# Attention kernel on one core: one projection of Q and K instead of two, rotation by half-row exchange, casts moved into the next head

## The chip, the core and the metric

The kernel runs on one core of a Trainium2 chip. A core has five engines that run side by side, each through its own list of instructions in order: TensorE (matmuls, written PE in the profile, its weight loads PEld), VectorE (DVE), ScalarE (ACT), GpSimd (POOL) and SyncE (SP, here the issuer of all DMA transfers). They wait for each other through semaphores. TensorE writes into PSUM, eight banks of 128 rows by 512 float32 numbers; all else lies in SBUF. The metric is device time in microseconds (us), from launch to the last write.

## The reference, cut to what matters

A transformer block over 2048 positions of width 128: normalised input, attention with 16 heads of 64, then a mixture of 8 experts. The part that the change touches:

```
q, k, v = jnp.split(qkv, 3, axis=-1)
sin, cos = _rope_sin_cos(s, dh)
q = q * cos + _rotate_half(q) * sin      # rotate_half([x1, x2]) = [-x2, x1]
k = k * cos + _rotate_half(k) * sin
scores = jnp.einsum('bhqd,bhkd->bhqk', q, k) / jnp.sqrt(jnp.float32(f))
scores = scores + alibi[None]
scores = jnp.where(causal == 0, -1000000000.0, scores)
weights = jax.nn.softmax(scores, axis=-1)
attn = jnp.einsum('bhqk,bhkd->bhqd', weights, v)
```

## The kernel before

**Precision.** Each large product is made of three matmuls, on a high part and a low part of both operands (high x high, low x high, high x low), so every operand is cast to a high part and the rest is kept as a low part.

**Three stages.** Setup (normalisation, V for all heads, projection of heads 0 and 1), the head loop, and the experts, which the change doesn't touch but for one buffer.

**The head loop.** `slots` runs slot -1 to slot 15. In slot h each engine goes through `NPAIR` = 18 steps, called pairs. A pair is two strips of scores, a strip being up to 512 queries against 128 keys, in the causal triangle (36 strips). In slot h, four heads are in work at once:

- head h is attended: `score` (TensorE) three pairs ahead (`SCORE_LEAD`), `exponentiate` (ScalarE, twice: once to float16, L751, once to float32, L752) two pairs ahead, `weights_low` (L375: the difference of the two, on GpSimd or VectorE by the table `LOW_BY`) one pair ahead, `weigh` (TensorE) in its pair. After the last strip of a block of 512 queries, `normalise` (VectorE).
- head h+1 gets its row maxima: 34 banks of scores in `max_bank` (TensorE, L941) in pairs 1 to 12, each reduced by VectorE (L523). In pair 13 the maxima are turned (L952), negated by VectorE (L534) and sent by SyncE into a row of `Qx` (L1249).
- head h+2 is placed: when all of head h is scored, SyncE (`place`, L1223 and L1230) copies its rotated Q and K, high and low parts, from `qk_parts` to the operands `Kx`, `Qx` (semaphore `s_kx`, needed by the maxima), `Kl` and `Ql` (`s_kq`, needed by the scores), in copies of 64 rows of 8 KB.
- head h+3 is projected: in pairs 13 to 16, for each of 4 blocks of 512 positions, `project` (L917 to L919) makes two banks, one of Q and K, one of the same with the two halves of each swapped, since the weights `wqk` hold both (256 columns). VectorE (`rope`, L503) multiplies the first by cos into `qk`, the second by sin into `rope_sin`; GpSimd adds the two (`sum_block`, L846); ScalarE casts the high part a pair later (`high`, L739), VectorE takes the low part a pair after that (`low_block`, L513). `HIGH_AT` and `LOW_AT` hold these pairs: 14 to 17, and 15 to 17.

The maxima, the turn and the projection share a ring of three PSUM banks: TensorE may fill one when its last content has been read (`ring_free`).

**Setup.** 16 tiles of V are projected (L1044 to L1046) into two pairs of banks, copied out by ScalarE (L777) and VectorE (L588). Between them, at tiles 1, 3, 5, 7 and 8, 10, 12, 14, stand the projections of heads 0 and 1, both banks of `psJ` for each block, so each block waits until the last one is rotated. The tables (`table_loads`: position rows and cos/sin) come by two transfers behind 14 setup loads; ScalarE waits for them before it goes on with the normalisation.

Of the kernel before, what the change touches and what calls it, by code (L numbers as in the profile page):

```python
# [14 lines left out]
P = 128  # L15
T = 2048
# [11 lines left out]
QKW = 256  # L28
# [11 lines left out]
CREDIT = 64  # L40

# [62 lines left out]
LOW_BY = [int(j % 2 == 0 or 2 <= j // 2 < 14) for j in range(NS)]  # L104
# [60 lines left out]
def build(nc, x, c_col, wmod, cossin, ext, consts, wqk, bqk, wv, bv, wout, bout,  # L165
          wg, bg, w1, b1, w2, b2, out):
    ctx = ExitStack()
    with ctx:
# [6 lines left out]
        def sem(name):  # L175
# [30 lines left out]
        bqk_sb = sb("bqk_sb", [P, 2, H], F32)  # L206
# [55 lines left out]
        router = [*(att_flat[0:E, (k + 1) * TB:(k + 2) * TB] for k in range(3)), wf[0:E].rearrange("p a b -> p (a b)")]  # L262
# [29 lines left out]
        s_proj = sem("half_projected")  # L292
# [58 lines left out]
               (("sc", NPAIR), ("exp", NPAIR), ("lo", NB), ("rope", 2 * NB), ("att", NB), ("neg", 1), ("pv", NS))}  # L351
# [33 lines left out]
        def unit_bank(n):  # L385
# [6 lines left out]
            (bqk_sb[:], bqk), (wg_sb[:], wg), (bg_sb[:, 0:1], bg), (b1_sb[:], b1), (b2_sb[:], b2)]  # L392
        table_loads = [(stage[:, T:2 * T], ext.rearrange("h s r t -> (h s r) t")), (cs[:], cossin)]
# [3 lines left out]
        def _(dve):  # L397
# [95 lines left out]
            def rope(g, k, bank):  # L493
                b, half = k // 2, k % 2
                t = slice(b * TB, (b + 1) * TB)
                wait(dve, s_proj, g.count(2 * NB, k + 1))
                if half == 0:
                    wait(dve, s_lo, g.count(NB, b + 1 - NB))
                    dst = qk[:, t]
                else:  # L500
                    wait(dve, s_qk, g.count(NB, b - 1))
                    dst = rope_sin[:, b % 2, :]
# [49 lines left out]
            def slot(h, attend, maximum, placing, projecting):  # L552
                for p in range(NPAIR):
# [19 lines left out]
                    if projecting:  # L573
                        for b in range(NB):
                            if LOW_AT[b] == p:
                                low_block(h.plus(3), b)
# [4 lines left out]
            for t in range(NT + 4):  # L581
# [789 lines left out]
```

## Time and profile before

| | |
|---|---|
| time, median of 2 runs | 1232.7 us (1229.7 to 1235.7) |
| the profiled execution: its own time | 1242.1 us |
| its span, first to last instruction | 1240.3 us |
| mean granted TensorE clock | 0.928 of full speed |
| busy: TensorE (PE) | 1091.7 us, 88% |
| weight loads (PEld) | 870.2 us, 70% |
| VectorE (DVE) | 868.9 us, 70% |
| ScalarE (ACT) | 775.9 us, 63% |
| GpSimd (POOL) | 695.1 us, 56% |
| DMA | 109.5 MB |

How to read the rows further down. The busy-time view of a stretch gives its start and end, its length in us, then the busy us of PE, PEld, DVE, ACT and POOL with the count of instructions, the mean granted clock of TensorE (1.00 is 2.4 GHz, 0.50 is 1.2 GHz), the busy share of the DMA engines and GB/s. The timeline gives start, length, engine, line, operation, output<-inputs, rows x columns, and in brackets the idle time before it and who ended it. Matmuls overlap, so their spacing is read from their starts. A group of instructions has: total busy us, mean ns of one, idle time before. The view of one line gives min/median/max in ns. The list of waits gives the sum in us, how often, and the longest.

### The profile page before, as it was taken

How to read it: one execution, taken by the hardware profiler on the slowest of the kernel's cores; microseconds unless marked ns; L12 is line 12 of the kernel's file. 1: busy time of each engine (PE TensorE's matmuls, PEld its weight loads, DVE VectorE, ACT ScalarE, POOL GpSimd, SP SyncE). 2: the span in 40 equal slices, each digit the busy share in tenths (PEclk: the TensorE clock that was granted, in tenths of full speed). 3: DMA queues.
4: the chain of work that ended last, by engine and by line, in shares of the span. 5: the costliest groups of instructions: out<-in, count | busy, mean ns of one | idle time of the engine just before them, and what ended most of it. 6: DMA issues, size and time to landing. Idle time of an engine off the chain costs nothing. (4 is left out here: it accounts for less than half of the span.)

```text
span 1240.3 us, 26674 instructions
## 1 busy us (share of the span) xinstructions
PE 1091.7 (88%) x10564; PEld 870.2 (70%) x10564; DVE 868.9 (70%) x1528; ACT 775.9 (63%) x964; POOL 695.1 (56%) x576
## 2 busy tenths in 40 slices
PE   1465789999999999999999999999998597999997
PEld 1343468778787777877878778777887475777875
DVE  6555757887778767788777876778671365688786
ACT  1233057767667665676757775667778375778775
POOL 0011058888788776787968876778888920000000
PEclk9888579999899888999989997899999798999998
DMA  6033660642715517073370743517352445040200
GB/s 232 10 143 120 124 126 20 125 105 41 143 32 113 118 27 143 3 143 78 68 143 4 141 89 56 126 20 139 71 139 86 153 169 105 1 77 20 58 10 9
DMA packets 125919, 109.51 MB, mean 88 GB/s; under 512 B 103097, under 2 KB 107714, under 8 KB 118882
## 3 DMA queue, kind: packets, MB, share of 16 engines
q1 hardware_dynamic: 125794, 107.80, 38.4%
q8 instruction: 83, 1.36, 0.5%
q14 instruction: 42, 0.34, 0.1%
HBM read 38.38 MB, written 18.94 MB: 46 GB/s over the span
## 5 line engine op out<-in xcount | busy, mean ns | idle before, releaser
L375 POOL TENSOR_TENSOR prob_lo<-prob,prob_hi 128x512 f16<-128x512 f32 (+1 forms) x480 | 553.6, 1174 | 115.5 <-ACT prob L752 110.7
L523 DVE TENSOR_REDUCE mxp<-psB 128x1 f32<-128x512 f32 (+3 forms) x640 | 349.0, 604 | 125.3 <-PE psB L946 66.3
L751 ACT ACTIVATE prob_hi<-psA 128x1024 f16<-128x1024 f32 (+1 forms) x288 | 281.0, 976 | 170.4 <-PE psA L972 103.4
L752 ACT ACTIVATE prob<-psA 128x1024 f32<-128x1024 f32 (+1 forms) x288 | 279.7, 971 | 0.0
L969 PE MATMUL psA<-Qx,Kx 69*128 69x512 f32 (+3 forms) x640 | 248.3, 392 | 25.1 <-ACT prob L752 24.9
L999 PE MATMUL psB<-v,prob_hi 128*128 128x65 f16 x2176 | 241.5, 197 | 14.9 <-issue 13.7
L999 PEld LDWEIGHTS psB<-v,prob_hi 128*128 128x128 f16 x2176 | 206.3, 98 | 62.3 <-issue 50.9
L1001 PE MATMUL psB<-v,prob_hi 128*128 128x64 f16 x2176 | 240.4, 198 | 0.0
L1003 PE MATMUL psB<-v,prob_lo 128*128 128x65 f16 x2176 | 239.2, 195 | 0.0
L972 PE MATMUL psA<-Ql,Kl 128*128 128x512 f32 (+3 forms) x640 | 236.2, 379 | 0.0
L941 PE MATMUL psB<-Kx,Qx 68*128 68x512 f32 (+3 forms) x640 | 217.8, 443 | 14.9 <-DMA Qx<-qk_parts 14.9
L1003 PEld LDWEIGHTS psB<-v,prob_lo 128*128 128x128 f16 x2176 | 208.6, 101 | 0.0
L1001 PEld LDWEIGHTS psB<-v,prob_hi 128*128 128x128 f16 x2176 | 208.2, 99 | 0.0
L846 POOL TENSOR_TENSOR qk<-qk,rope_sin 128x512 f32<-128x512 f32 x64 | 99.4, 1554 | 119.7 <-DVE rope_sin L503 119.6
L969 PEld LDWEIGHTS psA<-Qx,Kx 69*128 69x128 f32 x640 | 127.1, 199 | 47.8 <-ACT prob L752 30.3
L972 PEld LDWEIGHTS psA<-Ql,Kl 128*128 128x128 f32 x640 | 127.7, 199 | 19.6
L941 PEld LDWEIGHTS psB<-Kx,Qx 68*128 68x128 f32 x640 | 117.8, 213 | 31.7 <-issue 15.4
L657 DVE TENSOR_TENSOR qk_parts<-prob,qk_parts 128x512 fp32r<-128x512 f32 x128 | 85.8, 690 | 45.1 <-ACT qk_parts L803 42.7
L739 ACT CAST qk_parts<-qk 128x512 fp32r<-128x512 f32 x64 | 39.7, 620 | 96.1 <-POOL qk L846 96.1
L797 ACT ACTIVATE prob<-psA,b_sb 128x512 f32<-128x512 f32 x96 | 66.1, 688 | 44.4 <-PE psA L1125 39.8
L803 ACT ACTIVATE qk_parts<-psA,b_sb 128x512 fp32r<-128x512 f32 x128 | 87.2, 683 | 6.5 <-PE psA L1125 4.1
L375 DVE TENSOR_TENSOR prob_lo<-prob,prob_hi 128x512 f16<-128x512 f32 x96 | 74.0, 770 | 21.1 <-ACT prob L752 19.3
(179 smaller groups left out, 1539.0 us busy)
## 6 DMA issues: line engine op xcount, KB each, us to landing
Kl<-qk_parts SPq DMA_DIRECT2D x32, 512.0 KB, 9.5
Ql<-qk_parts SPq DMA_DIRECT2D x32, 512.0 KB, 9.7
Kx<-qk_parts SPq DMA_DIRECT2D x16, 512.0 KB
Qx<-qk_parts SPq DMA_DIRECT2D x16, 512.0 KB
v<-v_scratch SPq DMA_DIRECT2D x32, 256.0 KB, 6.0
att_scratch<-att SPq DMA_DIRECT2D x16, 512.0 KB, 7.6
v_scratch<-prob_hi SPq DMA_DIRECT2D x16, 256.0 KB, 2.0
v_scratch<-prob_lo SPq DMA_DIRECT2D x16, 256.0 KB, 2.3
```

Source lines behind the costliest of these rows:

```text
L375: engine.tensor_tensor(strip(prob_lo, h, j), prob[:, j % 4, c0:c1], strip(prob_hi, h, j), ALU.subtract).then_inc(s_pl[LOW_BY[j]], 1)
L523: red = dve.tensor_reduce(mxp[:, qt, k0 // TB:k0 // TB + 1], ring(k)[:, col:col + w], AX.X, ALU.max)
L751: act.activation(prob_hi[:, 2 * n:2 * n + 2, :].rearrange("p a b -> p (a b)")[:, c0:c1], scores, ACT.Exp)
L752: act.activation(prob[:, 2 * (p % 2):2 * (p % 2) + 2, :].rearrange("p a b -> p (a b)")[:, c0:c1], scores, ACT.Exp).then_inc(s_exp, 1)
L803: act.activation(hidden(qk_hi, q), unit_bank(q), ACT.Relu, bias=b1_sb[:, q % NQ:q % NQ + 1]).then_inc(s_hh, 1)
L846: pool.tensor_tensor(qk[:, t], qk[:, t], rope_sin[:, b % 2, :], ALU.add).then_inc(s_qk, 1)
L941: mm = pe.matmul(ring(k)[:, col:col + w], Qx[0:KA, g.par, qt * P:(qt + 1) * P], Kx[0:KA, g.par, k0:k0 + w], start=first, stop=True, skip_g ...
L969: pe.matmul(o, Kx[0:KM, h.par, k], Qx[0:KM, h.par, q0:q0 + w], start=first, stop=False, skip_group_check=True)
L972: mm = pe.matmul(o, Kl[:, h.par, k], Ql[:, h.par, q0:q0 + w], start=False, stop=True, skip_group_check=True)
L999: pe.matmul(o, hi, v[:, 0:VW], start=(kt == 0 and t == 0), stop=False, skip_group_check=True)
L1001: pe.matmul(o[:, 0:DH], hi, v[:, VW:VW + DH], start=False, stop=False, skip_group_check=True)
L1003: mm = pe.matmul(o, lo, v[:, 0:VW], start=False, stop=(kt == TPB * b + min(t, 2)), skip_group_check=True)
```

## The change

- **One projection.** `wqk` keeps 128 columns, in the row order Q 0-31, K 0-31, Q 32-63, K 32-63. The swapped halves of Q and K are then rows 64-127 against rows 0-63 of the same bank. `project` makes one bank per block; `rope` makes three operations on it: all 128 rows by cos, and two of 64 rows by sin that write the other half of the rows. GpSimd's sum is as before. In setup the blocks alternate between the two banks of `psJ`.
- **Maxima from pair 0**: the 34 banks spread over pairs 0 to 12. The ring has 39 entries for 43.
- **Casts later.** The high parts of head h+3 are made in pairs 2, 5, 7 and 11 of the next slot, the low parts in pairs 3, 6, 8 and 12 (`blocks_at`).
- **Strips.** Two more strips of a head (one each of pairs 3 and 8) have their low part made by VectorE instead of GpSimd.
- **Transfers.** Operands are placed by twelve copies of 32 rows instead of six of 64, same bytes. cos/sin come by eight transfers instead of one, the bias of Q and K by four, a head's weights by two of 128-byte pieces.

```diff
-RING = [("max", m) for m in range(NM)] + [("turn", 0)] + [("proj", k) for k in range(2 * NB)]
-MAX_FROM, MAX_TO = 1, 13
-PROJ_FROM = 13
+MAX_TO = 13
+PROJ_AT = [13, 14, 15, 16]
+for _p in range(NPAIR):
+    _new = [("max", m) for m in range(NM) if m * MAX_TO // NM == _p]
-HIGH_AT = [PROJ_FROM + b + 1 for b in range(NB)]
-LOW_AT = [min(PROJ_FROM + b + 2, NPAIR - 1) for b in range(NB)]
+HIGH_AT = [NPAIR + p for p in (2, 5, 7, 11)]
+LOW_AT = [NPAIR + p for p in (3, 6, 8, 12)]
+def blocks_at(at, p, h, projecting, projected):
+    return ([(h.plus(2), b) for b in range(NB) if projected and at[b] == p + NPAIR] +
+            [(h.plus(3), b) for b in range(NB) if projecting and at[b] == p])
-LOW_BY = [int(j % 2 == 0 or 2 <= j // 2 < 14) for j in range(NS)]
+LOW_PAIRS = (0, 1, 3, 8, 14, 15, 16, 17)
+LOW_BY = [int(j % 2 == 0 or j // 2 not in LOW_PAIRS) for j in range(NS)]
...
-                dve.scalar_tensor_tensor(dst, bank, bqk_sb[:, half, bass.ds(index(g), 1)], cs[:, half, t],
-                                         ALU.add, ALU.mult).then_inc(s_rope, 1)
+                dve.scalar_tensor_tensor(qk[:, t], bank, bias, cs[:, 0, t], ALU.add, ALU.mult).then_inc(s_rope, 1)
+                wait(dve, s_qk, g.count(NB, b - 1))
+                for dst, src in ((slice(0, DH), slice(DH, P)), (slice(DH, P), slice(0, DH))):
+                    dve.scalar_tensor_tensor(rope_sin[dst, b % 2, :], bank[src, :], bias[src, :], cs[src, 1, t],
+                                             ALU.add, ALU.mult).then_inc(s_rope, 1)
...
-                pe.matmul(bank, wh[:, g.par, c], hTh[:, t], start=True, stop=False)
-                pe.matmul(bank, wl[:, g.par, c], hTh[:, t], start=False, stop=False)
-                pe.matmul(bank, wh[:, g.par, c], hTl[:, t], start=False, stop=True).then_inc(s_proj, 1)
+                pe.matmul(bank, wh[:, g.par, :], hTh[:, t], start=True, stop=False)
+                pe.matmul(bank, wl[:, g.par, :], hTh[:, t], start=False, stop=False)
+                pe.matmul(bank, wh[:, g.par, :], hTl[:, t], start=False, stop=True).then_inc(s_proj, 1)
...
-                        if g or b:
-                            wait(pe, s_rope, Head(0, g).count(2 * NB, 2 * b))
-                        for half in range(2):
-                            project(Head(0, g), 2 * b + half, psJ[:, half, :])
+                        if g or b > 1:
+                            wait(pe, s_rope, Head(0, g).count(ROPES, 3 * b - 3))
+                        project(Head(0, g), b, psJ[:, b % 2, :])
...
-                for done, dst, src in ((s_kx, Kx[0:DH, k, :], hi[DH:P, :]), (s_kx, Qx[0:DH, k, :], hi[0:DH, :]),
+                for n in range(2):
+                    for rows, src in ((Kx, hi[ROWS_K[n], :]), (Qx, hi[ROWS_Q[n], :])):
+                        sp.dma_start(rows[quarter(n), k, :].bitcast(F32), src.bitcast(F32)).then_inc(s_kx[k], 16)
```

VectorE's list at the end of a slot, before, from the third block's rotation (pair 15) to the end of pair 17. L503 is the rotation, L375 a strip's low part, L513 the low part of the cast, L543 and L548 normalise.

```order
L503 SCALAR_TENSOR_TENSOR qk<-psB,bqk_sb,cs 128x512
L503 SCALAR_TENSOR_TENSOR rope_sin<-psB,bqk_sb,cs 128x512
L375 TENSOR_TENSOR prob_lo<-prob,prob_hi 128x512
L513 TENSOR_TENSOR qk_parts<-qk,qk_parts 128x512
L503 SCALAR_TENSOR_TENSOR qk<-psB,bqk_sb,cs 128x512
L503 SCALAR_TENSOR_TENSOR rope_sin<-psB,bqk_sb,cs 128x512
L375 TENSOR_TENSOR prob_lo<-prob,prob_hi 128x256
L513 TENSOR_TENSOR qk_parts<-qk,qk_parts 128x512
L375 TENSOR_TENSOR prob_lo<-prob,prob_hi 128x512
L513 TENSOR_TENSOR qk_parts<-qk,qk_parts 128x512 x2
L543 RECIPROCAL rden<-psB 128x4
L548 TENSOR_TENSOR att<-psB,rden 128x256
```

The same place after. L525 and L528 are the rotation, L401 a strip's low part, L568 and L573 normalise.

```order
L525 SCALAR_TENSOR_TENSOR qk<-psB,bqk_sb,cs 128x512
L528 SCALAR_TENSOR_TENSOR rope_sin<-psB,bqk_sb,cs 64x512 x2
L401 TENSOR_TENSOR prob_lo<-prob,prob_hi 128x512
L525 SCALAR_TENSOR_TENSOR qk<-psB,bqk_sb,cs 128x512
L528 SCALAR_TENSOR_TENSOR rope_sin<-psB,bqk_sb,cs 64x512 x2
L401 TENSOR_TENSOR prob_lo<-prob,prob_hi 128x256
L401 TENSOR_TENSOR prob_lo<-prob,prob_hi 128x512
L568 RECIPROCAL rden<-psB 128x4
L573 TENSOR_TENSOR att<-psB,rden 128x256
```

The four low parts of the cast are gone from here, and each block has a third rotation. They stand now in the middle of the slot, among the maxima. VectorE after, from pair 2 to pair 8 (L548 reduces a bank, L538 is the low part of the cast):

```order
L401 TENSOR_TENSOR prob_lo<-prob,prob_hi 128x512
L548 TENSOR_REDUCE mxp<-psB 128x1 x4
L538 TENSOR_TENSOR qk_parts<-qk,qk_parts 128x512
L548 TENSOR_REDUCE mxp<-psB 128x1 x3
L568 RECIPROCAL rden<-psB 128x4
L573 TENSOR_TENSOR att<-psB,rden 128x256
L548 TENSOR_REDUCE mxp<-psB 128x1 x6
L538 TENSOR_TENSOR qk_parts<-qk,qk_parts 128x512
L548 TENSOR_REDUCE mxp<-psB 128x1 x2
L401 TENSOR_TENSOR prob_lo<-prob,prob_hi 128x512
L548 TENSOR_REDUCE mxp<-psB 128x1 x3
L538 TENSOR_TENSOR qk_parts<-qk,qk_parts 128x512
```

Before, there were only reductions and normalisations between the same places.

ScalarE's list at the end of a slot, before: the cast (L739) stands ahead of each pair's exponentials in pairs 14 to 17.

```order
L739 CAST qk_parts<-qk 128x512
L751 ACTIVATE prob_hi<-psA 128x1024
L752 ACTIVATE prob<-psA 128x1024
L739 CAST qk_parts<-qk 128x512
L751 ACTIVATE prob_hi<-psA 128x768
L752 ACTIVATE prob<-psA 128x768
L739 CAST qk_parts<-qk 128x512
L751 ACTIVATE prob_hi<-psA 128x1024
L752 ACTIVATE prob<-psA 128x1024
L739 CAST qk_parts<-qk 128x512
L751 ACTIVATE prob_hi<-psA 128x768
L752 ACTIVATE prob<-psA 128x768
```

After, the same exponentials (L773, L774) follow each other with nothing between, and the first cast (L761) comes three pairs later, in pair 2 of the next slot.

```order
L773 ACTIVATE prob_hi<-psA 128x768
L774 ACTIVATE prob<-psA 128x768
L773 ACTIVATE prob_hi<-psA 128x1024
L774 ACTIVATE prob<-psA 128x1024
L773 ACTIVATE prob_hi<-psA 128x768
L774 ACTIVATE prob<-psA 128x768
L773 ACTIVATE prob_hi<-psA 128x1024
L774 ACTIVATE prob<-psA 128x1024
L773 ACTIVATE prob_hi<-psA 128x1024
L774 ACTIVATE prob<-psA 128x1024
L761 CAST qk_parts<-qk 128x512
```

## Rows read from the trace of the kernel before

**Rows 1.** Busy time by stretch: setup, and periods of the head loop.

```profile
54.80:131.50 76.70, 43.11 (x144) 32.13 (x145) 35.91 (x40) 21.60 (x24) 11.85 (x10) 0.81 0.39 129
154.70:207.40 52.70, 48.89 (x458) 38.99 (x459) 34.83 (x63) 32.44 (x37) 36.48 (x32) 0.84 0.39 75
207.40:885.10 677.70, 647.17 (x7606) 526.85 (x7605) 513.15 (x884) 462.10 (x533) 538.72 (x454) 0.94 0.43 86
571.10:620.60 49.50, 47.15 (x586) 38.45 (x585) 39.35 (x68) 35.53 (x42) 41.48 (x35) 1.00 0.46 91
724.40:781.30 56.90, 54.56 (x586) 44.39 (x585) 39.69 (x68) 35.51 (x42) 41.50 (x35) 0.85 0.40 79
885.10:927.10 42.00, 41.31 (x562) 33.87 (x562) 28.40 (x57) 32.91 (x37) 34.38 (x30) 1.00 0.66 154
```

**Rows 2.** Busy time by stretch, inside two periods.

```profile
571.10:584.00 12.90, 12.73 (x149) 10.80 (x147) 10.17 (x15) 8.02 (x11) 9.50 (x7) 1.00 0.46 96
584.00:589.20 5.20, 3.02 (x29) 2.04 (x30) 5.17 (x7) 3.97 (x5) 3.58 (x4) 1.00 1.05 222
590.10:620.30 30.20, 30.20 (x384) 24.41 (x381) 23.56 (x47) 22.98 (x26) 27.46 (x26) 1.00 0.34 64
633.00:639.30 6.30, 3.98 (x57) 2.86 (x54) 6.16 (x8) 4.37 (x6) 4.67 (x4) 1.00 1.05 221
639.30:649.50 10.20, 10.20 (x77) 8.29 (x74) 4.54 (x9) 5.21 (x6) 6.08 (x6) 0.50 1.02 186
```

**Rows 3.** Timeline of TensorE, pairs 16 to 0 around 584 us.

```profile
580.60 0.48 PE L917 MATMUL psB<-hTh,wh 128*128 128x512 f32 x1
...
582.06 0.28 PE L969 MATMUL psA<-Qx,Kx 69*128 69x256 f32 x1
...
586.82 0.50 PE L969 MATMUL psA<-Qx,Kx 69*128 69x512 f32 x1 [1.12 <-ACT prob L752]
...
589.16 0.19 PE L999 MATMUL psB<-v,prob_hi 128*128 128x65 f16 x1 [1.05 <-issue]
```

**Rows 4.** Timeline of VectorE in the same period.

```profile
574.98 0.75 DVE L503 SCALAR_TENSOR_TENSOR qk<-psB,bqk_sb,cs 128x512 f32<-128x512 f32 x1 [1.16 <-PE psB L919]
575.68 0.75 DVE L503 SCALAR_TENSOR_TENSOR rope_sin<-psB,bqk_sb,cs 128x512 f32<-128x512 f32 x1
...
578.19 0.75 DVE L503 SCALAR_TENSOR_TENSOR qk<-psB,bqk_sb,cs 128x512 f32<-128x512 f32 x1 [1.17 <-PE psB L919]
...
583.50 1.76 DVE L513 TENSOR_TENSOR qk_parts<-qk,qk_parts 128x512 fp32r<-128x512 f32 x1
```

**Rows 5.** Timeline of ScalarE at the same place.

```profile
584.74 0.62 ACT L739 CAST qk_parts<-qk 128x512 fp32r<-128x512 f32 x1 [0.88 <-POOL qk L846]
```

**Rows 6.** VectorE: two single lines (whole span), two groups (571.1 to 620.6).

```profile
L513 DVE TENSOR_TENSOR qk_parts<-qk,qk_parts x64: 677/1160/1777, 74.3 to 851.8; 128x512 fp32r<-128x512 f32 x64
...
L534 DVE TENSOR_SCALAR negm<-psB x16: 278/279/279, 154.7 to 927.1; 16x128 fp32r<-16x128 f32 x16
...
L375 DVE TENSOR_TENSOR prob_lo<-prob,prob_hi 128x512 f16<-128x512 f32 x5 | 4.4, 872 | 0.0
...
L523 DVE TENSOR_REDUCE mxp<-psB 128x1 f32<-128x128 f32 x4 | 1.1, 281 | 0.0
```

**Rows 7.** SyncE's timeline at the placement, and the landing of L1230's copies.

```profile
577.32 0.52 SPq L1230 DMA_DIRECT2D Kx<-qk_parts  x1
...
578.52 4.31 SPq L1230 DMA_DIRECT2D Kl<-qk_parts  x2
...
DMA to landing us min/median/max: 8.7/9.7/10.4
```

**Rows 8.** Setup: TensorE's timeline at 80 us, and two rows of the waits.

```profile
80.09 0.50 PE L917 MATMUL psB<-hTh,wh 128*128 128x512 f32 x1 [2.48 <-DVE rope_sin L503]
...
PE psB L917 <- DVE rope_sin L503: 19.3, 7, 3.8
...
ACT Kl L717 <- DMA cs<-in_cossin: 6.4, 1, 6.4
```

More of the change, by code:

```diff
@@ L137, in multiplied, with quarter @@
     return XC * (e // E) + (2 * (e % E) if e % E else 1)
+def quarter(n):
+    return slice(n * (P // 4), (n + 1) * (P // 4))
+HALVES = [(quarter(n), quarter(m)) for n, m in enumerate((0, 2, 1, 3))]
+OTHER_HALVES = [(quarter(n), quarter(m)) for n, m in enumerate((1, 3, 0, 2))]
+ROWS_Q, ROWS_K = (quarter(0), quarter(2)), (quarter(1), quarter(3))
 class Head:
@@ L492, in _, with rope @@
             link(dve.tensor_tensor(wo_lo[:], wo_f, wo_hi[:], ALU.subtract), "wol")
-            def rope(g, k, bank):
-                b, half = k // 2, k % 2
+            def rope(g, b, bank):
                 t = slice(b * TB, (b + 1) * TB)
[L496 to L502, printed above, removed]
-                dve.scalar_tensor_tensor(dst, bank, bqk_sb[:, half, bass.ds(index(g), 1)], cs[:, half, t],
-                                         ALU.add, ALU.mult).then_inc(s_rope, 1)
+                bias = bqk_sb[:, bass.ds(index(g), 1)]
+                wait(dve, s_proj, g.count(NB, b + 1))
+                wait(dve, s_lo, g.count(NB, b + 1 - NB))
+                dve.scalar_tensor_tensor(qk[:, t], bank, bias, cs[:, 0, t], ALU.add, ALU.mult).then_inc(s_rope, 1)
[3 more added lines that the diff above has]
+                                             ALU.add, ALU.mult).then_inc(s_rope, 1)
             def low_block(g, b):
@@ L572, in slot @@
                             weights_low(dve, h.plus(1), j - NS)
[L573 to L576, printed above, removed]
+                    for g, b in blocks_at(LOW_AT, p, h, projecting, attend and placing):
+                        low_block(g, b)
                 if attend:
@@ L756, in slot @@
                 for p in range(NPAIR):
-                    if projecting:
-                        for b in range(NB):
-                            if HIGH_AT[b] == p:
-                                high(h.plus(3), b)
-                        if p == SPLIT_AT:
-                            weights_high(h.plus(3))
+                    for g, b in blocks_at(HIGH_AT, p, h, projecting, attend and placing):
+                        high(g, b)
+                    if projecting and p == SPLIT_AT:
+                        weights_high(h.plus(3))
                     if attend and p + EXP_LEAD < NPAIR:
@@ L932, in ring_free @@
                 else:
-                    wait(pe, s_rope, of.plus(3).count(2 * NB, i + 1))
+                    wait(pe, s_rope, of.plus(3).count(ROPES, 3 * i + 3))
             def max_bank(g, k):
@@ L937, in max_bank @@
                 if m == 0:
[L938 removed]
+                    wait(pe, s_kx[g.par], g.turns(KX))
                 first = True
@@ L1200, in load_weights @@
                 wait(sp, s_wl, g.count(1, -1))
-                sp.dma_start(wf[:, g.par, :], wqk[bass.ds(n, 1)].rearrange("a p c -> p (a c)")
-                             ).then_inc(s_w[g.par], 16)
+                for half in range(2):
+                    sp.dma_start(wf[:, g.par, half * DH:(half + 1) * DH].rearrange("p (a c) -> p a c", a=2),
+                                 wqk[n, :, 0:P].rearrange("p (a s c) -> p s a c", a=2, s=2)[:, half]
+                                 ).then_inc(s_w[g.par], 16)
             def load_values(g):
```

104 lines of the change are left out of this document (53 added, 51 removed).

## The prediction, made before the changed kernel ran

> **What bounds the kernel now.** I read the busy time by stretch first. The head loop repeats: between one head's negated maxima (L534) and the next lies one period, and the 13 whole periods with a projection in them run from 207.4 to 885.1 us [rows 1]. That is 677.7 of the execution's 1242.1 us. A period at full clock takes 49.5 us, with TensorE busy for 47.15, GpSimd 41.5, VectorE 39.35, ScalarE 35.5 [rows 1]. TensorE sets the pace, with VectorE 10 us behind it. Thirteen such periods would be 643.5 to 644.2 (49.5 to 49.6 each), so the other 33.5 us are periods at a lower clock: the slowest takes 56.9 at a mean clock of 0.85 [rows 1].
>
> Then the inside of one period. From 590.1 to 620.3 (pairs 1 to 12, the maxima) TensorE never pauses: 30.20 busy of 30.20. From 584.0 to 589.2 it works only 3.02 of 5.20 us [rows 2]. One head later the same hole lies at 633.0 to 639.3 (3.98 of 6.30), and right behind it the granted clock is 0.50 (the 1.2 GHz level) for 10.2 us; behind the first the clock stayed at 1.00 [rows 2]. So the hole costs 2.2 us in itself in every period, and in some the clock after it.
>
> What makes the hole: ScalarE's cast of rotated Q and K waits for GpSimd's sum (0.88 us idle, then 0.62 of cast) ahead of the exponentials [rows 5]; TensorE's next scores wait 1.12 us for that exponential [rows 3]; VectorE is late too, with a low part of the cast that takes 1.76 against 0.68 undisturbed [rows 4, 6]. The casts sit exactly where the projection and the rotation sit.
>
> **The change, part by part.**
>
> *Projection (removed from TensorE).* Two banks of three matmuls take from 580.60 to 582.06, so 0.73 us a bank [rows 3]. A head loses four of its eight: 2.92 us of TensorE in each period. On the path, since TensorE is what the others wait for.
>
> *The casts leave the last pairs.* Their hole goes with them. What a period is without both shows at 885.1 to 927.1, where no head is left to project: 42.0 us, clock 1.00 [rows 1]. Adding the four remaining banks, 42.0 + 2.92 = 44.9 us is TensorE's period after the change, all else hidden.
>
> *VectorE (added).* A block was two operations and is three (one of 128 rows, two of 64), so 12 a head for 8. The trace has no 64-row rotation. Lower bound: half of 0.70, if time went by rows. Against it, a 16-row operation of 128 columns takes 279 ns, and a maximum over 128 rows and 128 columns 281 [rows 6]: columns set the time. Upper bound: the full row's 0.75 without any overlap, plus a few hundredths. I take 0.70, the distance between starts of neighbouring rotations (574.98 to 575.68) [rows 4]: 4 x 0.70 = 2.8 us more. Strips of pairs 3 and 8 move from GpSimd: 2 x 0.87 = 1.7 [rows 6]. Together 39.35 + 4.5 = 43.9 us of VectorE in a period, against 44.9 for TensorE. The cover that hid VectorE's work, 10 us, is down to one.
>
> A rule speaks against the half rows. The Trainium skill (VectorE: DVE Perf Modes, section "Two Vector instructions with no wait between them") says that an instruction that starts in another quarter of the partitions than the last one waits until all earlier ones have ended. By it each half and the operation behind it would lose its overlap with its neighbour (0.75 long, 0.70 between starts): 12 x 0.05, so 0.6 us a period. No row of before shows it.
>
> *Where VectorE's load is.* In pairs 13 to 16 TensorE has 3.21 us a pair (574.98 to 578.19) and then 3.21 - 0.73 = 2.48. VectorE needs three rotations of 0.70 and a strip of 0.68, so 2.78, up to 2.96 with less overlap [rows 4, 6]. Four pairs run over by 1.2 to 1.9 us. The middle is fuller too: four casts of 1.16 median come to 24.41 of 30.20 us there [rows 2, 6], on one pair more. The ring of three banks lets VectorE fall behind by about a pair before TensorE notices. I take 1.6 us a period for all of it: **46.5 us a period** (45 if hidden, 48 if both stretches show). 13 x 46.5 = 604.5.
>
> *The clock.* The drop in these rows stands right behind a stretch in which TensorE was 63% busy; the stretches at 97% and more have none behind them [rows 2]. With the casts gone I expect no stretch like it, so no drop: 677.7 - 604.5 = **73.2 us**, of which 33.5 are clock.
>
> *GpSimd and ScalarE.* GpSimd loses two strips and half of a weight split (41.5 to about 39), ScalarE keeps its casts but waits for no fresh sum, since they come 5 to 7 pairs later. Both hidden under 46.5; uncovered, a cast on ScalarE costs 0.62 [rows 5].
>
> *Maxima from pair 0, and the copies that feed them.* The 34 banks spread over 13 pairs, so pair 0 now has three. They need Kx and Qx of that head, whose copies SyncE issues when the last pair is scored: 577.32, which is 6.2 us after L534 [rows 7]. Two 512 KB copies hold the queue for 4.31 us, and such a copy lands 8.7 to 10.4 after its issue, most of it behind others [rows 7]. Before, they were due at 590, with 2 to 7 us in hand. After, they start 1.4 earlier (two banks fewer) and are due at about 13.3 us, 584.4: issue 575.9, two copies' data 4.3 us, and some 2 of latency give 582.2. Two us in hand. Bytes are the same, in pieces of 32 rows for 64; I cost it at nothing, and price the other case below.
>
> *First period* (154.7 to 207.4, 52.7 us [rows 1]): four banks and the casts go, part of it at half clock: -2.
>
> *Setup.* TensorE's projection there waits for the rotation of the block before, since both banks are in use: 2.48 us at 80.09, 19.3 us in seven waits [rows 8]. Now one block uses one bank and the next block the other, so this wait goes. What comes next is VectorE, with a third rotation per block (+0.7), and a clock at half in places (0.81 mean [rows 1]). Of 19.3 I take 7, with 0 and 14 as ends. The tables go the other way: ScalarE waits 6.4 us for cos and sin [rows 8], which come in eight transfers instead of one, behind three more for the bias: +1.5 (0 to 4). Net -5.5.
>
> The last two heads and the expert stage have no edit on their path: 0.
>
> **Sum**: 1242.1 - 73.2 - 2 - 5.5 = 1161.4. The profiled execution is 9 us above the median of the two timed runs (1232.7), but a drop-free loop doesn't depend on how many drops a run had, so it stands: **1161 us**.
>
> **The rivals.**
>
> *The port.* The cast's low part on VectorE takes 677, 1160 or 1777 ns [rows 6]: the spread of 1.1 us is one GpSimd operation. After, the four casts and two strips lie in the middle, where GpSimd is busy 27.46 of 30.20 us [rows 2]. If all six are blocked fully, casts cost 4 x (1.78 - 1.16) = 2.5 more and strips 2 x 0.9 = 1.8 more: VectorE 48.2, and with its overhang a period of 49.3, no gain. The hole at the end would still be gone, so 1242.1 + 13 x (49.3 - 46.5) - 80.7 = 1198. It decides from a mean cast of about 1.5 us. Against: the casts are already contended where they are. The Trainium skill (SBUF — State Buffer, section "Who interferes with whom") has this as a lock: of GpSimd and a VectorE operation with two SBUF inputs, the later one waits until the earlier has finished. The trace's three levels agree; how often it hits in the middle is what the rule leaves open.
>
> *The clock still drops.* A new hole of 2 us anywhere in the period (VectorE's overhang in one piece) keeps the 33.5 us: 1161 + 33.5 = 1195. For it: VectorE's spare time is nearly gone. Against: an overhang spread over four pairs leaves TensorE at 85% or more.
> Both together: 1198 + 33.5 = 1231, no change.
>
> *The other side: the copies are late.* If a 32-row copy holds the queue as long as a 64-row one (2.15 us), Kx and Qx land 4.3 us later, 2.3 behind their due time, at pair 0 of every period. TensorE stands still in one piece: the period is back at 49, and the clock can drop in each of 13 instead of some, at 5 us each. 1161 + 13 x (2.5 + 5) = 1259, and up to 1272 if the wait is 3.5. It decides from about 2 us of extra landing time. Against: the queue's time goes by bytes (4-row transfers ahead of them pass in 0.3 us).
>
> **How the numbers follow.** My forecast 0.50 (own range 1145 to 1185: period 45 to 48, setup ends); the port alone 0.18 (1185 to 1215); the clock alone 0.15 (1180 to 1210); both 0.11 (1215 to 1245); late copies 0.06. A change of under 2% of 1232.7, so 1208 to 1257, is about what a measurement can't tell from none. Faster takes the forecast and most of the two single rivals, 0.78; same 0.16; slower 0.06. The range: 1142, below the forecast's end, to 1215, which leaves out both-together and the late copies.
>
> **What would show it.** In the profile after: L534 to L534 of 46.5 us with clock 1.00 in nearly every period; projection groups of 64 matmuls per line in place of 128; the half rotations at about 0.75 us each; VectorE busy 44 us a period; the casts at 1.2 to 1.3 us mean; no idle time of TensorE in front of L941's line by a DMA outside the first head; the projection in setup without a wait for the rotation. I am wrong if half rotations take under 0.5 or over 0.9, if the casts' mean is over 1.5, or if the clock still falls behind the last pairs.

## The result and the profile after

| | before | after |
|---|---|---|
| median | 1244.7 us (10 runs, 1229.6 to 1256.2) | 1157.5 us (11 runs, 1152.4 to 1166.9) |
| profiled execution: own time, span | 1242.1, 1240.3 us | 1154.6, 1152.9 us |
| mean granted clock | 0.928 | 0.957 |

The ratio is 0.936, 95% interval 0.932 to 0.941: 6.4% faster. Forecast: 1161 us, range 1142 to 1215. The two spans differ by 87.4 us. These are the stretches of the kernel after, cut at the same events as [rows 1] (columns: start and end, length, busy us of PE, PEld, DVE, ACT, POOL with instruction counts, granted clock, DMA share, GB/s):

```profile
60.20:119.70 59.50, 35.74 (x120) 24.82 (x121) 42.45 (x48) 22.45 (x24) 11.31 (x10) 0.82 0.50 167
142.90:188.90 46.00, 43.88 (x449) 34.59 (x450) 39.80 (x69) 30.92 (x37) 34.87 (x30) 0.89 0.43 84
188.90:788.30 599.40, 576.95 (x7448) 466.25 (x7447) 555.41 (x963) 453.77 (x532) 521.49 (x428) 1.00 0.49 96
557.70:603.70 46.00, 44.37 (x574) 35.79 (x573) 42.66 (x74) 34.89 (x42) 40.15 (x34) 1.00 0.49 96
788.30:839.30 51.00, 47.82 (x563) 38.80 (x562) 31.69 (x60) 33.14 (x37) 33.54 (x29) 0.87 0.53 126
839.30:1152.90 313.60, 275.72 (x1690) 217.35 (x1688) 202.25 (x348) 216.48 (x322) 70.46 (x44) 0.95 0.25 68
```

| stretch | before | after | moved | forecast |
|---|---|---|---|---|
| up to the first V projection | 54.8 | 60.2 | +5.4 | +1.5 |
| V projection to first maxima | 76.7 | 59.5 | -17.2 | -7 |
| maxima of head 0 | 23.2 | 23.2 | 0 | 0 |
| first period | 52.7 | 46.0 | -6.7 | -2 |
| 13 periods with a projection | 677.7 | 599.4 | -78.3 | -73.2 |
| last period, no projection | 42.0 | 51.0 | +9.0 | 0 |
| last head and experts | 313.2 | 313.6 | +0.4 | 0 |

Inside a period, VectorE's timeline from pair 13 on (start, length, engine, line, operation, output<-inputs, shape, and idle time in brackets), the place of [rows 4]:

```profile
558.35 0.75 DVE L525 SCALAR_TENSOR_TENSOR qk<-psB,bqk_sb,cs 128x512 f32<-128x512 f32 x1 [0.42 <-PE psB L937]
559.13 1.53 DVE L528 SCALAR_TENSOR_TENSOR rope_sin<-psB,bqk_sb,cs 64x512 f32<-64x512 f32 x2
560.70 0.69 DVE L401 TENSOR_TENSOR prob_lo<-prob,prob_hi 128x512 f16<-128x512 f32 x1
```

From here four blocks run with no gap, one each 2.95 us, while TensorE has only about 2.48 us of work a pair. GpSimd is full at the same place:

```profile
562.49 1.16 POOL L401 TENSOR_TENSOR prob_lo<-prob,prob_hi 128x512 f16<-128x512 f32 x1
563.70 1.78 POOL L866 TENSOR_TENSOR qk<-qk,rope_sin 128x512 f32<-128x512 f32 x1
565.44 1.16 POOL L401 TENSOR_TENSOR prob_lo<-prob,prob_hi 128x512 f16<-128x512 f32 x1
566.65 1.77 POOL L866 TENSOR_TENSOR qk<-qk,rope_sin 128x512 f32<-128x512 f32 x1
```

In this stretch TensorE waits twice for an exponential, 0.29 and 1.34 us, where [rows 3] has 1.12 and 1.05. Of TensorE's timeline, then ScalarE's:

```profile
563.65 0.47 PE L987 MATMUL psA<-Qx,Kx 69*128 69x512 f32 x1 [0.29 <-ACT prob L774]
569.45 0.50 PE L987 MATMUL psA<-Qx,Kx 69*128 69x512 f32 x1 [1.34 <-ACT prob L774]
```

```profile
561.56 1.02 ACT L773 ACTIVATE prob_hi<-psA 128x1024 f16<-128x1024 f32 x1 [2.35 <-DVE prob_lo L401]
...
564.51 0.81 ACT L773 ACTIVATE prob_hi<-psA 128x768 f16<-128x768 f32 x1 [1.01 <-DVE prob_lo L401]
...
567.46 1.02 ACT L773 ACTIVATE prob_hi<-psA 128x1024 f16<-128x1024 f32 x1 [1.44 <-PE psA L996]
```

The exponentials are behind: those at 561.56 and 564.51 waited for strips on VectorE. The one at 567.46, which TensorE then waits for, started only when its own scores were there.

TensorE: 44.37 busy and 1.63 of wait make 46.0. The moved casts are quick in the middle. VectorE's groups over one period, and all 64 low parts of the cast (min/median/max in ns):

```profile
L528 DVE SCALAR_TENSOR_TENSOR rope_sin<-psB,bqk_sb,cs 64x512 f32<-64x512 f32 x8 | 6.0, 750 | 0.3
L538 DVE TENSOR_TENSOR qk_parts<-qk,qk_parts 128x512 fp32r<-128x512 f32 x4 | 3.7, 916 | 0.0
```

```profile
L538 DVE TENSOR_TENSOR qk_parts<-qk,qk_parts x64: 674/684/1529, 78.0 to 787.6; 128x512 fp32r<-128x512 f32 x64
```

### The profile page after: what moved, and what is told of

It reads as the page before. It is cut to its first block and busy times, and to the rows that moved or that the text cites. A ratio compares the mean times of both kernels' runs of the same rounds, so it can differ in the third digit from the quotient of the medians.

```text
span 1152.9 us, 26414 instructions
## 1 busy us (share of the span) xinstructions
PE 1015.6 (88%) x10372; PEld 803.0 (70%) x10372; DVE 927.6 (80%) x1624; ACT 768.1 (67%) x964; POOL 673.6 (58%) x544
## 3 DMA queue, kind: packets, MB, share of 16 engines
q8 instruction: 82, 1.34, 0.5%
## 5 line engine op out<-in xcount | busy, mean ns | idle before, releaser
L401 POOL TENSOR_TENSOR prob_lo<-prob,prob_hi 128x512 f16<-128x512 f32 (+1 forms) x448 | 529.3, 1205 | 75.6 <-ACT prob L774 68.9
L773 ACT ACTIVATE prob_hi<-psA 128x1024 f16<-128x1024 f32 (+1 forms) x288 | 281.6, 978 | 195.0 <-DVE prob_lo L401 84.0
L548 DVE TENSOR_REDUCE mxp<-psB 128x1 f32<-128x512 f32 (+3 forms) x640 | 348.6, 602 | 52.2 <-PE psB L964 36.0
L774 ACT ACTIVATE prob<-psA 128x1024 f32<-128x1024 f32 (+1 forms) x288 | 281.1, 976 | 0.0
L1017 PE MATMUL psB<-v,prob_hi 128*128 128x65 f16 x2176 | 233.4, 194 | 1.3 <-POOL prob_lo L401 1.2
L1017 PEld LDWEIGHTS psB<-v,prob_hi 128*128 128x128 f16 x2176 | 201.7, 97 | 45.6 <-issue 28.1
L1019 PE MATMUL psB<-v,prob_hi 128*128 128x64 f16 x2176 | 232.5, 196 | 0.0
L1021 PE MATMUL psB<-v,prob_lo 128*128 128x65 f16 x2176 | 231.0, 192 | 0.0
L959 PE MATMUL psB<-Kx,Qx 68*128 68x512 f32 (+3 forms) x640 | 207.2, 425 | 20.3 <-DMA Qx<-qk_parts 20.2
L1019 PEld LDWEIGHTS psB<-v,prob_hi 128*128 128x128 f16 x2176 | 203.5, 97 | 0.0
L866 POOL TENSOR_TENSOR qk<-qk,rope_sin 128x512 f32<-128x512 f32 x64 | 105.5, 1648 | 88.8 <-DVE rope_sin L528 86.8
L959 PEld LDWEIGHTS psB<-Kx,Qx 68*128 68x128 f32 x640 | 109.7, 201 | 36.7 <-issue 20.4
L401 DVE TENSOR_TENSOR prob_lo<-prob,prob_hi 128x512 f16<-128x512 f32 (+1 forms) x128 | 111.2, 877 | 25.2 <-ACT prob L774 18.2
L679 DVE TENSOR_TENSOR qk_parts<-prob,qk_parts 128x512 fp32r<-128x512 f32 x128 | 85.8, 690 | 45.1 <-ACT qk_parts L823 42.7
L528 DVE SCALAR_TENSOR_TENSOR rope_sin<-psB,bqk_sb,cs 64x512 f32<-64x512 f32 x128 | 96.0, 750 | 4.1
```

The costliest lines, as they stand in the source:

```text
L401: engine.tensor_tensor(strip(prob_lo, h, j), prob[:, j % 4, c0:c1], strip(prob_hi, h, j), ALU.subtract).then_inc(s_pl[LOW_BY[j]], 1)
L528: dve.scalar_tensor_tensor(rope_sin[dst, b % 2, :], bank[src, :], bias[src, :], cs[src, 1, t], ALU.add, ALU.mult).then_inc(s_rope, 1)
L548: red = dve.tensor_reduce(mxp[:, qt, k0 // TB:k0 // TB + 1], ring(k)[:, col:col + w], AX.X, ALU.max)
L773: act.activation(prob_hi[:, 2 * n:2 * n + 2, :].rearrange("p a b -> p (a b)")[:, c0:c1], scores, ACT.Exp)
L774: act.activation(prob[:, 2 * (p % 2):2 * (p % 2) + 2, :].rearrange("p a b -> p (a b)")[:, c0:c1], scores, ACT.Exp).then_inc(s_exp, 1)
L866: pool.tensor_tensor(qk[:, t], qk[:, t], rope_sin[:, b % 2, :], ALU.add).then_inc(s_qk, 1)
```

## Experiments

Each is an edit of the kernel after unless it says otherwise. All ratios are to the kernel before, run in the same rounds. A "period" is read between negations as in [rows 1]; the stretches shown as one period in experiments 1, 2 and 3 have its length and start a little off a negation, which moves no busy time by more than 0.1 us.

**1. The projection's matmuls given back.** In the head loop each bank is computed twice.

```diff
+                if not isinstance(g.pair, int) or g.pair > 0:
+                    pe.matmul(bank, wh[:, g.par, :], hTh[:, t], start=True, stop=False)
+                    pe.matmul(bank, wl[:, g.par, :], hTh[:, t], start=False, stop=False)
+                    pe.matmul(bank, wh[:, g.par, :], hTl[:, t], start=False, stop=True)
```

> The changed kernel, with the three matmuls of each projected block issued twice in the head loop (the second time starts the bank anew), so TensorE has its old count of projection matmuls and everything else is as changed. If TensorE's 2.9 us a head were taken off the path: periods of 46.1 + 2.9 = 49.0 us, 14 of them, so about 1157 + 41 = 1198 us. Rival, VectorE is the bound by now and TensorE's saving is mostly hidden: under 1172 us.

Measured: 1174.7 us (ratio 0.945, 0.940 to 0.951), between the two expectations. One period:

```profile
572.50:620.20 47.70, 47.29 (x586) 38.15 (x585) 42.95 (x76) 34.92 (x42) 40.21 (x34) 1.00 0.50 93
```

TensorE works 2.9 us more a period, but the period grows by 1.7 only (46.0 to 47.7). The other 1.2 us fill the waits that VectorE makes. So the halved projection brings about 22 of the 87 us, in 13 periods. The whole time grew by 17 only. The first period lost 4.4 us, but the last one took 44.3 for 51.0: TensorE waited 2.4 us for the copies of Qx there, and no half clock came behind it.

**2. The casts put back** into pairs 14 to 17, all else as after.

```diff
-HIGH_AT = [NPAIR + p for p in (2, 5, 7, 11)]
-LOW_AT = [NPAIR + p for p in (3, 6, 8, 12)]
+HIGH_AT = [14, 15, 16, 17]
+LOW_AT = [15, 16, 17, 17]
```

> The changed kernel, with the casts back in pairs 14 to 17 (high) and 15 to 17 (low) of the slot that projects. If the casts there make the hole and the hole brings the clock down: 2.2 us in each of 13 periods plus about 33 us at half clock, 1157 + 29 + 33 = 1219 us, and granted clock under 1.00 in some of the periods. If the hole costs only itself: 1186. Rival, the gain is all from the matmuls and the place of the casts doesn't matter: under 1165 us.

Measured: 1268.4 us (1.023, 1.015 to 1.030), slower than the kernel before and 49 us over my expectation. One period, and within another the hole and what follows it:

```profile
312.40:367.00 54.60, 49.28 (x579) 39.74 (x576) 45.45 (x75) 35.22 (x42) 39.30 (x34) 0.91 0.44 82
```

```profile
373.00:377.90 4.90, 2.75 (x28) 1.00 1.02 231
377.90:388.10 10.20, 10.20 (x83) 0.50 0.65 116
```

(The second fence has PE only.) The period is 8.6 us longer than after: TensorE's idle time is 5.3 for 1.6 us, and 4.9 more busy us come from 10.2 us at the 1.2 GHz level, which stand in each of the last twelve of the 13 periods. ScalarE's cast shows the reason:

```profile
373.00 0.62 ACT L761 CAST qk_parts<-qk 128x512 fp32r<-128x512 f32 x1 [1.92 <-POOL qk L866]
```

GpSimd's sum comes later, since VectorE has a third rotation ahead of it: 1.92 us of waiting, for 0.88 in [rows 5]. So the rest of the change without the move of the casts is a loss, of 1.5 to 3.0%.

**3. The casts moved alone, in the kernel before.** Both projections and full rotations stay.

```diff
-HIGH_AT = [PROJ_FROM + b + 1 for b in range(NB)]
-LOW_AT = [min(PROJ_FROM + b + 2, NPAIR - 1) for b in range(NB)]
+HIGH_AT = [NPAIR + p for p in (2, 5, 7, 11)]
+LOW_AT = [NPAIR + p for p in (3, 6, 8, 12)]
```

> The kernel before, with only the casts moved into pairs 2 to 12 of the next slot; both projections, all its matmuls, maxima from pair 1. If the casts make the hole and with it the drops of the clock: 33.5 us of clock and 2.2 x 13 = 29 us of hole less, about 1242 - 62 = 1180 us. Rival, the hole is the load of VectorE and GpSimd in the last pairs and stays with the casts gone: over 1225 us.

Measured: 1174.4 us (0.945, 0.940 to 0.951), no half clock in the 13 periods:

```profile
555.00:602.30 47.30, 47.21 (x590) 38.23 (x587) 38.69 (x69) 35.21 (x42) 41.57 (x36) 1.00 0.47 95
```

TensorE is busy 47.21 of 47.30 us: the hole of 2.2 is gone to the last tenth, and the clock with it. This one edit brings 68 us by the spans (1240.3 to 1172.7).

**4. Full rows.** One 128-row rotation by sin instead of two halves; the exchange of the halves is left out, so Q and K are not the reference's.

```diff
-                for dst, src in ((slice(0, DH), slice(DH, P)), (slice(DH, P), slice(0, DH))):
+                for dst, src in ((slice(0, P), slice(0, P)),):
```

> The changed kernel, with one rotation by sin over all 128 rows instead of two over 64 (the exchange of the halves is left out, so the rotation computed is another one). VectorE loses four operations a head. If VectorE's overhang in the last pairs is on the path, as forecast with 1.6 us a period: 1157 - 14 x 1.6 = 1135 us. If VectorE is the bound everywhere: 2.8 x 14 = 39 less, 1118. Rival, VectorE's added work is hidden: 1157 within 5.

Measured: 1152.1 us (0.930, 0.922 to 0.937). VectorE's timeline in the same stretch:

```profile
557.28 0.75 DVE L525 SCALAR_TENSOR_TENSOR qk<-psB,bqk_sb,cs 128x512 f32<-128x512 f32 x1 [0.42 <-PE psB L937]
557.94 0.74 DVE L528 SCALAR_TENSOR_TENSOR rope_sin<-psB,bqk_sb,cs 128x512 f32<-128x512 f32 x1
558.60 0.68 DVE L401 TENSOR_TENSOR prob_lo<-prob,prob_hi 128x512 f16<-128x512 f32 x1
```

Starts lie 0.66 apart, for 0.78 with the half rows. So the exchange costs VectorE more than one operation: 0.78 for it and 0.12 twice for its neighbours, 1.02 us a block. VectorE pauses between the first three blocks now (0.51 and 0.21 us), and its later strips there are longer (0.99 and 1.28 us for 0.69), so its blocks start 2.51 to 2.69 us apart. GpSimd has its sum (1.74) and strip (1.16) back to back, a pair each 2.75 to 2.83 us. Of the 4.1 us that VectorE is spared per head, 1.6 come back as longer strips over the whole head. Of the 13 periods six take 44.6 to 45.4 us and seven are longer, up to 52.5. The waits of TensorE in one of these (316.2 to 364.5 us) show what came next (us in total, times, longest):

```profile
PE psB L959 <- DMA Qx<-qk_parts: 1.5, 1, 1.5
PE psA L987 <- ACT prob L774: 0.6, 1, 0.6
```

The maxima of pair 0 wait for the copies of Qx. In the six short periods this wait is 0.2 to 0.8 us; in six of the longer seven it is 1.2 to 1.6 and the clock falls behind it, in the seventh (46.4) it is 1.0 and the clock stays. A shorter period hits the copies. So the time lies beside the rival, 1157 within 5, though VectorE's work was not hidden: the six short periods are 0.6 to 1.4 us shorter than 46.0, and the longer seven lose that again behind the copies.

**5. Maxima one pair later** (pairs 1 to 12, as before the change), to give the copies time.

```diff
-    _new = [("max", m) for m in range(NM) if m * MAX_TO // NM == _p]
+    _new = [("max", m) for m in range(NM) if 1 + m * (MAX_TO - 1) // NM == _p]
```

> The changed kernel, with the 34 maxima banks over pairs 1 to 12 again instead of 0 to 12. In the changed kernel the copies of Kx and Qx came 3.0 us late for pair 0 in the one period without a projection (788 to 839 us), and the clock stood at half for 13.7 us behind it. If pair 0 is the cause: that period back at 42 instead of 51 us, so 1157 - 9 = 1148 us. Rival, the drop there has another cause, and 12 pairs crowd VectorE: 1157 to 1170 us.

Measured: 1182.1 us (0.9475, 0.946 to 0.949), 25 us over the kernel after. The last period does fall to 42.6, but the others take 47.0 to 52.4: TensorE waits 1.9 to 2.3 us in them for exponentials, mostly in three places for two, three periods hold 13.7 us at half clock and three more 3.4. Starting the maxima in pair 0 is thus worth about 1 us a period by itself, which I had not counted as a gain at all.

**6. The tables in one transfer each**, their rows laid out by the host.

```diff
-            *((bqk_sb[dst, :], bqk[src, 0, :]) for dst, src in HALVES), (wg_sb[:], wg), (bg_sb[:, 0:1], bg), (b1_sb[:], b1), (b2_sb[:], b2)]
+            (bqk_sb[:], bqk[:, 0, :]), (wg_sb[:], wg), (bg_sb[:, 0:1], bg), (b1_sb[:], b1), (b2_sb[:], b2)]
-        table_loads = [(stage[:, T:2 * T], ext.rearrange("h s r t -> (h s r) t")), *((cs[dst, 0, :], cossin[src, 0, :]) for dst, src in HALVES),
-                       *((cs[dst, 1, :], cossin[src, 1, :]) for dst, src in OTHER_HALVES)]
+        table_loads = [(stage[:, T:2 * T], ext.rearrange("h s r t -> (h s r) t")), (cs[:], cossin)]
```

> The changed kernel, with cos and sin laid out for it ahead of the launch, so that they come in one transfer instead of eight, and the bias in one instead of four. The changed kernel began the V projection 5.4 us later than before. If the transfers in pieces cause that: 1157 - 5.4 = 1152 us, V projection from about 55 us on. Rival, it is something else in setup: V projection still at 60 us.

Measured: 1153.6 us (0.925, 0.922 to 0.928). ScalarE's wait for cos and sin, in the kernel after and here:

```profile
ACT Kl L739 <- DMA cs<-in_cossin: 12.0, 1, 12.0
```

```profile
ACT Kl L738 <- DMA cs<-in_cossin: 6.5, 1, 6.5
```

The V projection starts at 55.2 us instead of 60.2, so the eight pieces of the tables and the four of the bias cost 5 us together. In the profiled run the first period gave 3 back (49.0 for 46.0), with more of it at half clock.

**7. The setup's wait put back**: each block waits until the last one is rotated.

```diff
-                        if g or b > 1:
-                            wait(pe, s_rope, Head(0, g).count(ROPES, 3 * b - 3))
+                        if g or b:
+                            wait(pe, s_rope, Head(0, g).count(ROPES, 3 * b))
```

> The changed kernel, with the projections of setup waiting for the rotation of the block before, as they did before. V projection to first maxima takes 59.5 us in the changed kernel, 76.7 before. If the wait on the rotation was the cost: 72 to 77 us again, and 1157 + 15 = 1172 us. Rival, the halved matmuls give the gain: 62 us or less, and under 1162 us.

Measured: 1182.3 us (0.947, 0.9425 to 0.952). V projection to first maxima takes 79.1 us, for 59.5; TensorE's wait is back whole:

```profile
PE psB L935 <- DVE rope_sin L528: 24.3, 7, 4.7
```

19.6 us come with the wait of 24.3: four fifths of it was path.

**8. The strips of pairs 3 and 8 back on GpSimd.**

```diff
-LOW_PAIRS = (0, 1, 3, 8, 14, 15, 16, 17)
+LOW_PAIRS = (0, 1, 14, 15, 16, 17)
```

> The changed kernel, with the two strips of pairs 3 and 8 back on GpSimd. If the end of a head sets the period, and the middle has room on both engines: 1157 within 5 us. If VectorE in the middle is the bound: 1.8 us a period less, 1135. If GpSimd is short of time there (42.5 busy of 46): more than 1165.

Measured: 1161.7 us (0.931, 0.928 to 0.934), not told apart from the kernel after. Blocks at the slot's end still come each 2.95 us.

**9. The tables in one transfer, and in the period without a projection the maxima in pairs 1 to 12**, against the 9 us there; beside it the kernel after once more.

```diff
+RING_LAST = [[k for k, (kind, m) in enumerate(RING) if (1 + m * (MAX_TO - 1) // NM if kind == "max" else
+              next(p for p in range(NPAIR) if k in RING_AT[p])) == _p] for _p in range(NPAIR)]
...
-                    for k in RING_AT[p]:
+                    for k in (RING_LAST if maximum and not placing else RING_AT)[p]:
```

> The changed kernel with the tables in one transfer each and, in the one period that has no projection (the last one), the row maxima in pairs 1 to 12 instead of 0 to 11. If the only cause of the 9 us that this period lost is that the copies of Kx and Qx arrive after pair 0 wants them, the period takes 42 to 43 us (51.0 in the changed kernel), the periods before it stay at 46.1, the first V projection starts near 55, and the time is 1157 - 9 - 5 = about 1143 us. Rival: the wait only moves on and the half clock with it, or other periods drop to the half clock as in the run with the maxima one pair later everywhere: 1150 to 1160 us.

> The changed kernel unchanged, on the chip and in the rounds of the run beside it, as the measure for it: 1157 us within 5, last period of the loop about 51 us, the others 46.1.

Measured: 1149.6 us (0.924, 0.918 to 0.929) against 1162.5 (0.9305, 0.923 to 0.938). The tables' part is 5 us: in the two profiled executions the first negation comes 4.9 us earlier. The rest lies in stretches where both run the same list: the first period lost 2.9, and the 13 periods took 602.6 for 611.4 us with one drop of the clock for three. The last period didn't shrink. Its busy view in the kernel after (from where TensorE waits), in its second run (the whole period), and in this one:

```profile
797.00:801.20 4.20, 1.20 (x22) 0.99 1.01 215
801.20:814.90 13.70, 13.70 (x103) 0.50 1.03 283
```

```profile
800.20:847.60 47.40, 44.21 (x563) 35.80 (x562) 31.79 (x59) 33.02 (x37) 33.91 (x29) 0.93 0.58 136
```

```profile
799.70:803.70 4.00, 2.88 (x44) 1.00 1.04 229
803.70:824.20 20.50, 20.50 (x144) 0.50 0.82 209
```

The wait fell from 3.0 to 1.1 us, and the half clock behind it was 20.5 us long. With the same wait of 3.0, the kernel after took 51.0 in one run and 47.4 in the other. In experiment 5 a wait of 1.5 at this place had no half clock behind it, in experiment 1 one of 2.4 had none. Of six executions with a wait of 2.9 to 3.1 here (the two of the kernel after, experiments 4, 6, 7 and 8), one had 3.4 us of half clock, three 6.8 and two 13.7. The length of the wait in front doesn't say what follows. My rival came true here: the half clock stayed.

The second run of the kernel after shows the same in the loop. It took 611.4 us for the 13 periods, for 599.4, with three at 49.7, 52.3 and 49.8. The stretch at TensorE's longer wait, in the first run (569.45 above, then the same place in the fourth of the 13 periods) and in the second run's fourth:

```profile
565.90:569.90 4.00, 2.65 (x34) 2.07 (x34) 3.87 (x7) 2.06 (x3) 3.89 (x4) 1.00 0.96 205
336.60:340.60 4.00, 2.62 (x49) 2.02 (x46) 3.90 (x6) 3.05 (x4) 3.94 (x4) 1.00 1.06 221
```

```profile
339.60:343.60 4.00, 2.60 (x40) 1.87 (x36) 3.90 (x5) 3.25 (x4) 3.94 (x4) 1.00 0.93 195
343.60:357.30 13.70, 13.70 (x101) 11.28 (x101) 7.98 (x17) 7.19 (x10) 6.96 (x7) 0.50 0.89 183
```

2.65 and 2.62 of 4.00 us busy and the clock stays; 2.60 of 4.00 and it falls. In the fifth period both runs have a wait of 1.64 us, and only in the second the clock falls behind it.

## Why the prediction was right, and where not

The time, 1157 for 1161, is right, and the loop is right for the reasons given; the four smaller terms (tables, setup, first and last period) were off by 4 to 10 us each. That they cancel to 2 us is luck.

**Right: the hole and its clock.** Experiment 3 isolates it: 2.2 us a period and the drops, by the casts' place alone. Experiment 2 is the other direction. By the runs the casts' move is the body of the change: 68 us, and all the rest brings 20 on top (1172.7 to 1152.9 by the spans). Within that rest the halved matmuls are worth 22 in the 13 periods (experiment 1) and setup gains about 12, while VectorE's added work and the last period give some of it back.

**Right: the period.** Forecast 44.9 of TensorE and 1.6 of overhang, 46.5; measured 44.4 and 1.6. It lies where I put it, in pairs 13 to 16, because VectorE needs more than TensorE there. But it isn't VectorE alone: GpSimd's sum and strip take 2.94 of the same 2.95 us, and experiment 4 shows that it holds the pace at 2.8 when VectorE is relieved. I had written GpSimd off as "hidden under 46.5" by its sum over the period, when this stretch decides. Part of its 2.94 is in turn a wait for VectorE: the sum takes 1.26 us where none of VectorE's strips or low parts is running as it starts, and 1.78 here, where VectorE's strip (560.70) starts just ahead of it. All sums of the kernel after (min/median/max in ns):

```profile
L866 POOL TENSOR_TENSOR qk<-qk,rope_sin x64: 1261/1775/1789, 72.0 to 754.0; 128x512 f32<-128x512 f32 x64
```

**Mis-sized, in VectorE's term.** The half rows: I took 0.70 each, so 2.8 us a head. By experiment 4 the exchange costs 1.02 a block, 4.1 a head, which is above my upper bound of 0.75 and a few hundredths for the one operation, since it also takes the overlap of its neighbours. The Trainium skill (VectorE: DVE Perf Modes, section "Two Vector instructions with no wait between them") says that an instruction that starts in another quarter of the partitions waits for all earlier ones. The trace agrees: 0.78 between starts for a length of 0.75, where equal rows have 0.66. It gives no price; I weighed it at 0.05 an operation and left it out of the sum. The casts went the other way: 0.92 in the period shown, where I took 1.16, so VectorE had 42.7 us of work for 43.9. One figure of that part was read from the wrong column: 24.41 in [rows 2] is TensorE's weight loads. VectorE's is 23.56, and with four casts and two strips more the middle came to 29.9 of 30.20 us by my own costs. No term of the sum used it; measured were 28.00 of 30.50.

**Fallen: the port rival.** It decided from a mean cast of 1.5 us; the mean over all is 0.88 and the median 684 ns. Even in the old place it was 1.25 (experiment 2). GpSimd is busy 26.88 of 30.50 us in the middle (27.46 of 30.20 in [rows 2]), so the middle is not free. What decides is the moment at which a cast starts. The first pair of rows has a cast that starts just before GpSimd's next operation, the second one that starts during an operation:

```profile
594.00 0.68 DVE L538 TENSOR_TENSOR qk_parts<-qk,qk_parts 128x512 fp32r<-128x512 f32 x1
594.04 1.17 POOL L401 TENSOR_TENSOR prob_lo<-prob,prob_hi 128x256 f16<-128x256 f32 x1 [0.73 <-ACT prob L774]
```

```profile
581.28 1.50 DVE L538 TENSOR_TENSOR qk_parts<-qk,qk_parts 128x512 fp32r<-128x512 f32 x1
581.07 1.16 POOL L401 TENSOR_TENSOR prob_lo<-prob,prob_hi 128x512 f16<-128x512 f32 x1 [0.44 <-ACT prob L774]
```

The second cast ends 0.55 us behind the end of GpSimd's operation (582.78 for 582.23). All 64 casts, and all full strips of VectorE, of the kernels before and after follow this within 0.06 us: 0.68 us, or until 0.55 us behind the end of the operation in flight. Undisturbed (under 0.76 us) were 19 casts before and 37 after. So the lock is real, and what fell is the step from a busy GpSimd to a blocked cast.

**Half right: the clock still drops.** Not in the 13 periods of the profiled run, but the second had three drops there, 12 us in all, and the last period had one in both. My step from a stretch at 63% to a drop behind it was too strong: the kernel after has such a stretch in each period (2.65 of 4.00) and mostly no drop. [rows 2] had said so: 3.02 of 5.20 without, 3.98 of 6.30 with. The hole makes a drop possible; what decides is open. It is also the spread of the runs: the fastest, 1152.4 us, had a mean clock of 0.959, the slowest, 1166.9, one of 0.947.

**Wrong: the last period, +9 for 0.** I wrote that the copies of Kx and Qx have "two us in hand". The first is issued 4.8 us after the negation, as forecast from 577.32, and the maxima are due 13.4 us after it (forecast 13.3). SyncE's timeline of that steady period, then of the last one, then TensorE's in the last one:

```profile
562.52 0.56 SPq L1247 DMA_DIRECT2D Kx<-qk_parts  x1
...
565.69 2.25 SPq L1252 DMA_DIRECT2D Kl<-qk_parts  x2
```

```profile
791.89 0.56 SPq L1247 DMA_DIRECT2D Kx<-qk_parts  x1
```

```profile
800.60 0.48 PE L959 MATMUL psB<-Kx,Qx 68*128 68x512 f32 x1 [3.00 <-DMA Qx<-qk_parts]
```

In the last period the first maximum starts 8.7 us after the first copy's issue; in the steady one 8.55 are there (571.07 less 562.52). The step that failed is the landing: I allowed 6.3 us from the first issue (4.3 of data and 2 of latency), and it took 8.7. So nothing is in hand: TensorE waits 0.2 us for them in two of the 13 periods and 0.3 in one. With no projection the maxima are due 4 us earlier and the copies go out only 1.2 earlier (3.6 after the negation): 3.0 us late. The mechanism was my slower-side rival; I had also held it against the steady period alone, and not against the one where the projection is missing. The rival's own reason, 32-row copies holding the queue as long as 64-row ones, is not borne out: two of 256 KB hold it 2.25 us (565.69), one half of 4.31 for two of 512 KB in [rows 7]. By these rows it goes by bytes.

**Under-sized: setup, and the first period.** Of the 19.3 us wait I took 7, for the rotation and the low clock; the stretch fell by 17.2. Two things stand behind that. TensorE's idle time fell by 9.8 us (33.6 to 23.8), since the wait for the rotation went from 19.3 to 1.0 while waits for VectorE's low part of V (L611), which the kernel before doesn't have, came in with 6.6:

```profile
PE psA L1062 <- DVE prob_lo L611: 3.3, 3, 2.5
PE psB L1062 <- DVE prob_lo L611: 3.3, 5, 1.9
```

So VectorE did come next, as I had expected, but with 7.6 us of waits where I had allowed 12. What I left out is the other 7.4 us: TensorE is busy 35.74 us there for 43.11, with eight banks of projection less. On the other side the start came 5.4 us later, 5.0 of it by the pieces (experiment 6), beyond my range's end of 4. Net -11.8 for -5.5. The first period lost 6.7 for 2, 3.3 of them less time at half clock by its mean clock (0.84 x 52.7 gives 8.4 us missing, 0.89 x 46.0 gives 5.1); the same kernel with other tables took 49.0 there.

## What to carry to other kernels

When one engine looks idle over a period, add up each helper engine over the few pairs where its extra work stands: here GpSimd and VectorE, at 40 and 43 of 46 us, were both full for four pairs and cost 1.6 us. Work that only feeds the next head belongs where no helper is behind; moving it was worth three times what halving the matmuls was. And hold each deadline of a transfer against every kind of period, the last without its usual work above all: the slack there was 3 us shorter.

## What the runs showed of the hardware

- Two half-row operations on opposite halves cost VectorE more than two full-row ones: 0.78 us between starts for 0.66, and the neighbour behind pays too.
- TensorE at 65% for 4 us is followed by 13.7 us at the 1.2 GHz level in one execution and by full clock in the next, same kernel and place. A wait cut from 3.0 to 1.1 us was followed by more half clock, 20.5 us, not less.
- An operation of VectorE with two inputs in SBUF that starts while GpSimd works ends 0.55 us behind the end of GpSimd's operation; one that starts first takes its 0.68 us. So the same cast took 0.68 to 1.78 us, by its moment and not by GpSimd's busy share.
- A table in eight pieces and the bias in four, for one transfer each, made a wait of 6.5 us into 12.0.
